# Logits from the unscaled second norm, variance by ScalarE, first gate row's floor partly on ScalarE

**Profile.** One profiled execution on the slowest core, in us unless ns is written; L12 is line 12 of the kernel. 1 busy time (PEld: TensorE's weight loads), 2 busy tenths in 40 slices (PEclk: granted clock), 3 DMA queues, 4 the chain that ended last, 5 costly groups with the idle time before them and its releaser, 6 DMA issues. The chain is left out here.

```text
span 617.3 us, 6641 instructions; the slowest of 8 cores (610.0 to 617.3 us)
## 1 busy us (share of the span) xinstructions
PE 476.0 (77%) x1934; PEld 297.3 (48%) x1934; DVE 506.7 (82%) x1129; ACT 344.2 (56%) x566; POOL 407.1 (66%) x179
## 2 busy tenths in 40 slices
PE   2489999999799797997799896787668999440026
PEld 0267777775466455554555553334334444340015
DVE  4689764342989698998898999999987998599997
ACT  2313322226789889889789798798653431330003
POOL 0546633102999787897799897999999990097000
PEclk9999999997799798999799998999988999775559
DMA  7999432202422222246345776456124430000001
GB/s 204 327 312 280 145 104 70 68 1 53 153 86 99 72 87 69 86 126 209 142 130 190 218 263 172 169 176 185 36 51 129 148 133 0 1 2 1 1 1 69
DMA packets 25384, 73.50 MB, mean 119 GB/s; under 512 B 4019, under 2 KB 4659, under 8 KB 24260
## 3 DMA queue, kind: packets, MB, share of 16 engines
q1 hardware_dynamic: 25348, 73.07, 37.8%
HBM read 71.98 MB, written 1.08 MB: 118 GB/s over the span
## 5 line engine op out<-in xcount | busy, mean ns | idle before, releaser
L956 POOL TENSOR_TENSOR vy<-u_sb,bbc 128x1024 f32<-128x1024 f32 x128 | 301.3, 2385 | 66.5 <-DVE u_sb L1083 38.3
L1093 DVE TENSOR_TENSOR_SCAN hring<-bank_pair,vy 128x512 f32<-128x512 f32 x256 | 292.5, 1202 | 22.3 <-issue 9.1
L797 ACT ACTIVATE bank_pair<-dt_sb,alog 128x512 f32<-128x512 f32 x256 | 176.3, 689 | 59.2 <-DVE hring L1093 57.5
L514 PE MATMUL bank<-tmp,idn 128*128 128x512 f32 x220 | 109.5, 622 | 2.9 <-DVE zth L1110 2.2
L500 PE MATMUL bank<-idn,hring 128*128 128x128 f32 x512 | 73.9, 291 | 47.2 <-DVE hring L1093 47.1
L407 PE MATMUL bank<-hT_part,w_parts 128*128 128x512 f32 x384 | 97.9, 409 | 6.4 <-POOL hT_part L915 5.3
L500 PEld LDWEIGHTS bank<-idn,hring 128*128 128x128 f32 x512 | 60.9, 148 | 83.7 <-DVE hring L1093 78.0
L407 PEld LDWEIGHTS bank<-hT_part,w_parts 128*128 128x128 f32 x384 | 72.4, 191 | 29.1 <-POOL hT_part L915 7.3
L773 ACT ACTIVATE tmp<-bank,ccm 128x512 f32<-128x512 f32 x110 | 74.2, 675 | 4.4 <-PE bank L500 4.4
L908 POOL TENSOR_TENSOR w_parts<-wring,w_parts 128x1024 fp32r<-128x1024 f32 x16 | 38.6, 2420 | 50.0 <-DVE w_parts L1027 28.7
L583 PE MATMUL bank<-wring,z_sb 128*128 128x512 f32 x128 | 59.3, 611 | 2.7 <-DMA wring<-in_w_out 2.7
(11 more groups left out here) (156 smaller groups left out, 514.0 us busy)
## 6 DMA issues: line engine op xcount, KB each, us to landing
wring<-in_w_in SPq DMA_DIRECT2D x32, 512.0 KB, 4.7
wring<-in_w_mod SPq DMA_DIRECT2D x32, 512.0 KB, 6.3
bbc<-b_rows SPq DMA_DIRECT2D x63, 256.0 KB, 3.8
dt_sb<-in_w_mod_cols SPq DMA_DIRECT2D x8, 1024.0 KB, 16.1
wring<-in_w_out SPq DMA_DIRECT2D x16, 512.0 KB, 4.8
vy<-in_x SPq DMA_DIRECT2D x4, 512.0 KB, 7.5
u_sb<-in_x SPq DMA_DIRECT2D x1, 1024.0 KB, 11.7
z_sb<-in_x_proj SPq DMA_DIRECT2D x1, 768.0 KB, 16.6
```

The costliest lines, as they stand in the source:

```text
L514: pe.matmul(ps[2 + tt][:], idn[:], weighed(step, tt), start=(n == 0), stop=(n == N - 1 or step == PE_SUMS - 1)).then_inc(s["acc_done"], 1)
L797: act.activation(ps[6 + i % 2][:], dt_sb[:, kt, :], ACT.Exp, scale=alog[:, kt, n:n + 1]).then_inc(s["da_ready"], 1)
L956: pool.tensor_tensor(vy[:, i % VR:i % VR + 2], u_sb[:, kt % UR:kt % UR + 2], b, ALU.mult).then_inc(s["v_ready"], 1)
L1093: dve.tensor_tensor_scan(hring[:, i % HR], ps[6 + i % 2][:], vslot(i), 0.0, ALU.mult, ALU.add).then_inc(s["scan_done"], 1)
```

**Timings so far.**

| what | value |
|---|---|
| median of 3 runs | 615.87 us (615.24 to 622.23) |
| the profiled execution's own time | 619.03 us |
| its span, slowest core (core 6) | 617.3 us (cores 610.0 to 617.3) |
| VectorE busy | 506.7 us, 82% |
| TensorE busy | 476.0 us, 77% |
| GpSimd busy | 407.1 us, 66% |
| ScalarE busy | 344.2 us, 56% |
| DMA moved | 73.50 MB, mean 119 GB/s |

**Reference program.**

```python
mod = (silu(c) @ wmod).reshape(4, 6, 1, -1)
sa, ca, ga, sb, cb, gb = (mod[:, i] for i in range(6))
ga = (2 * (ga >= 0) - 1) * maximum(abs(ga), 0.25)      # gb the same
h = layernorm(x) * (1 + ca) + sa
x = x + ga * mamba(h)
h = layernorm(x) * (1 + cb) + sb
# ffn(h):
x_norm = h * rsqrt(mean(h * h) + 1.19e-07)
logits = x_norm @ [W_res, W_pre, W_post].T             # 24 per token
H_res = sinkhorn_log(logits[:16] + base, 50 iterations, tau=0.1)
H_pre, H_post = softmax(...), softmax(...)
x = x + gb * (mix of the four streams of h by H_res, plus a branch by H_pre, H_post)
```

**Patch.** ScalarE takes |ga| and a sign (+1 or -1) of the first gate row out of PSUM, in halves, in place of one copy; VectorE takes the maximum with 0.25 and applies the sign in one pass behind the last gate. The five GpSimd passes of that row go.

The second norm is split. VectorE forms the sums of `x1` along with it, then t = (x1 - mean) * (1 + cb) in halves, and TensorE turns t instead of the finished `h2`. ScalarE sums (x1 - mean)^2 for the variance. The logits are W t times rstd plus W sb; W sb comes from eight one-column products that turn the row sb, and eight products with those columns as broadcast weights. ScalarE copies the first half of each turned tile and VectorE the second. The two tiles are written out one behind the other in VectorE's program. Four warming products ahead of the second tile's transposes go. The cut hunk adds the semaphores `mean_ready t_done sb_mm sb_ev`.

```diff
@@ -67,7 +67,6 @@
 BALANCE_ASK = 7
 WARM = (4, 12)
 SSM_AFTER = {4: (), 5: (0,), 6: (1, 2), 7: (3, 4), 8: (5, 6), **{kt: (kt - 2,) for kt in range(9, KD)}}
-FLOOR_STEPS = (54, 56, 58, 60, 62)
 
 
 class Steps:
...
@@ -211,7 +210,7 @@
         modw = [dt_sb[:, 4 * r:4 * r + 4].rearrange("p (i a) t -> p i (a t)", i=2) for r in range(4)]
         c_line = tmp[0:1, 0:2].rearrange("p a t -> p (a t)")
         junk = tmp[:, 4:6].rearrange("p a t -> p (a t)")
-        signs = [xc_sb[:, 2 * i:2 * i + 2].rearrange("p a t -> p (a t)") for i in range(2)]
+        ga_sign, gb_sign = (xc_sb[:, 2 * i:2 * i + 2].rearrange("p a t -> p (a t)") for i in range(2))
         cacc = [tmp[:, i] for i in range(2)]
         rows = dt_sb[:, 0:8].rearrange("p (r a) t -> p r (a t)", r=4)
 
@@ -219,6 +218,8 @@
         ssq = tmp[0:E + 1, 4]
 
         wbr = xc_sb[:, 12:14, 0:C]
+        sb_cols, w_sb = modc[:, 0], st[:, 2:4].rearrange("p q a b -> p (q a b)")
+        sb_ps = [ps[7][:, NL * i:NL * i + n] for i, n in enumerate((KH, NL))]
 
         def vslot(i):
             return vy[:, i % VR]
@@ -567,6 +568,22 @@
                 pe.wait_ge(s["parts_ready"], m + 1)
                 pe.matmul(ps[MOD_BANKS[m]][:], corner[:], mod_parts[:, m % 2], start=True, stop=True).then_inc(s["sum_mm"], 1)
 
+            def shift_columns():
+
+                pe.wait_ge(s["da_ready"], GK * STEPS)
+                pe.wait_ge(s["scan_done"], GK * STEPS)
+                for k in range(KH):
+                    mm = pe.matmul(sb_ps[0][:, k:k + 1], rows[0:1, 1, k * P:(k + 1) * P], corner[0:1, 0:1], start=True, stop=True)
+                mm.then_inc(s["sb_mm"], 1)
+
+            def shift_logits():
+
+                pe.wait_ge(s["sb_ev"], 1)
+                pe.wait_ge(s["ffn_in"], 16 * 2)
+                for k in range(KH):
+                    mm = pe.matmul(sb_ps[1], sb_cols[:, k:k + 1].to_broadcast([P, P]), wlg[:, k, :], start=(k == 0), stop=(k == KH - 1))
+                mm.then_inc(s["sb_mm"], 1)
+
             def project_out(kt, tiles, halves=(0, 1)):
 
                 pe.wait_ge(*w_slot_in("out", kt))
@@ -621,11 +638,12 @@
                     pe.matmul(ps[bank][:, 0:C], corner[:], mod_parts[:, 0, 0:C], start=True, stop=True)
 
             pe.wait_ge(s["ffn_in"], 16 * 3)
+            shift_columns()
             for tt in range(MT):
                 if tt:
-                    keep_warm(0, WARM[0])
-                pe.wait_ge(s["h2_done"], tt + 1)
+                    shift_logits()
                 for j in range(2):
+                    pe.wait_ge(s["t_done"], 2 * tt + j + 1)
                     bank = 4 + j
                     if tt == 0 and j == 0:
                         pe.wait_ge(s["gate_read"], MT * KD)
@@ -635,6 +653,8 @@
                         mm = pe.transpose(ps[bank][:, k * P:(k + 1) * P], h2[:, tt, (4 * j + k) * P:(4 * j + k + 1) * P], idn[:])
                     mm.then_inc(s["h2_turned"], 1)
                 for k in range(KH):
+                    if tt and k == 0:
+                        pe.wait_ge(s["sb_ev"], 2)
                     if k % 4 == 0:
                         pe.wait_ge(s["h2_ev"], 2 * tt + k // 4 + 1)
                     mm = pe.matmul(ps[6 + tt][:, 0:NL], h2T[:, k, tt * P:(tt + 1) * P], wlg[:, k, :],
@@ -780,6 +800,15 @@
 
             def copy_mod(m):
                 act.wait_ge(s["sum_mm"], m + 1)
+                if m < 2:
+
+                    half = slice(m * 512, (m + 1) * 512)
+                    if m == 0:
+                        act.wait_ge(s["gate_read"], GK * MT)
+                    act.activation(rows[:, 0, half], ps[MOD_BANKS[m]][:], ACT.Abs)
+                    own.link(act.activation(ga_sign[:, half], ps[MOD_BANKS[m]][:], ACT.Sign))
+                    act.activation(ga_sign[:, half], ga_sign[:, half], ACT.Sign, scale=2.0, bias=1.0).then_inc(s["mod_ev"], 1)
+                    return
                 act.activation(rows[:, m // 2, (m % 2) * 512:(m % 2 + 1) * 512], ps[MOD_BANKS[m]][:], ACT.Identity,
                                bias=1.0 if m // 2 == 2 else 0.0).then_inc(s["mod_ev"], 1)
 
@@ -847,17 +876,24 @@
 
             act.preload_act_table_set("natural_log_exp_and_others")
             for tt in range(MT):
+                act.wait_ge(s["mean_ready"], tt + 1)
+                if tt:
+                    act.wait_ge(s["ssq2_done"], 2 * tt)
+                act.activation(sq_out, x1[:, tt], ACT.Square, bias=mv[:, tt, 0:1], accum_out=mv[:, tt, 1:2]).then_inc(s["ssq2_done"], 1)
+                if tt:
+                    act.wait_ge(s["sb_mm"], 2)
+                    act.activation(w_sb, sb_ps[1], ACT.Copy).then_inc(s["sb_ev"], 1)
+                act.wait_ge(s["h2_turned"], 2 * tt + 1)
+                act.activation(h2T[:, 0:4, tt * P:(tt + 1) * P], ps[4][:].rearrange("p (k c) -> p k c", c=P), ACT.Copy).then_inc(s["h2_ev"], 1)
                 act.wait_ge(s["var2_ready"], tt + 1)
                 own.link(act.activation(sm[:, 1, tt:tt + 1], sm[:, 0, tt:tt + 1], ACT.Ln))
                 act.activation(sm[:, 1, tt:tt + 1], sm[:, 1, tt:tt + 1], ACT.Exp, scale=-0.5).then_inc(s["rstd2_ready"], 1)
+                if tt == 0:
+                    act.wait_ge(s["sb_mm"], 1)
+                    act.activation(sb_cols, sb_ps[0], ACT.Copy).then_inc(s["sb_ev"], 1)
                 act.wait_ge(s["h2_done"], tt + 1)
-                if tt:
-                    act.wait_ge(s["ssq2_done"], tt)
+                act.wait_ge(s["ssq2_done"], 2 * tt + 1)
                 act.activation(sq_out, h2[:, tt], ACT.Square, accum_out=Lall[:, tt, NL:NL + 1]).then_inc(s["ssq2_done"], 1)
-                for j in range(2):
-                    act.wait_ge(s["h2_turned"], 2 * tt + j + 1)
-                    act.activation(h2T[:, 4 * j:4 * j + 4, tt * P:(tt + 1) * P], ps[4 + j][:].rearrange("p (k c) -> p k c", c=P), ACT.Copy
-                                   ).then_inc(s["h2_ev"], 1)
 
 
             requests = [[(rs1, rs0, ACT.Ln, 1.0), (rs1, rs1, ACT.Exp, -0.5)], [(Eb, Pb, ACT.Exp, 1.0)],
@@ -925,7 +961,6 @@
                 g = rows[:, r]
                 if part == 0:
                     pool.wait_ge(s["mod_ev"], 2 * r + 2)
-                    pool.wait_ge(s["gate_read"], GK * MT)
                     own.mark(pool.tensor_scalar(sign, g, 0.0, 2.0, ALU.is_ge, ALU.mult))
                     return
                 pool.wait_ge(s["pool_own"], own.n)
@@ -940,8 +975,6 @@
 
             for step in range(STEPS):
                 g, n = divmod(step, N)
-                if step in FLOOR_STEPS:
-                    floor_row(0, signs[0], FLOOR_STEPS.index(step), "ga_ready")
                 if step:
                     pool.wait_ge(*b_slot_in(step))
                 else:
@@ -956,7 +989,7 @@
                     pool.tensor_tensor(vy[:, i % VR:i % VR + 2], u_sb[:, kt % UR:kt % UR + 2], b, ALU.mult).then_inc(s["v_ready"], 1)
 
             for part in range(5):
-                floor_row(3, signs[1], part, "gb_ready")
+                floor_row(3, gb_sign, part, "gb_ready")
             pool.wait_ge(s["gb_ready"], 1)
             pool.wait_ge(s["h2_done"], MT)
             pool.wait_ge(s["ask"], BALANCE_ASK)
@@ -1156,25 +1189,58 @@
             for tt in range(MT):
                 last_gate(tt)
 
+            dve.wait_ge(s["mod_ev"], 2)
+            dve.scalar_tensor_tensor(rows[:, 0], rows[:, 0], G_MIN, ga_sign, ALU.max, ALU.mult).then_inc(s["ga_ready"], 1)
             dve.wait_ge(s["xres_in"], 16)
             dve.wait_ge(s["ga_ready"], 1)
-            for tt in range(MT):
+            def take_x1(tt, half):
+
+                cols = slice(512 * half, 512 * half + 512)
+                dve.wait_ge(s["out_mm"], 2 * tt + half + 1)
+                own.link(dve.tensor_tensor(prod[:, half], ps[2 * tt + half][:], rows[:, 0, cols], ALU.mult))
+                own.mark(dve.scalar_tensor_tensor(x1[:, tt, cols], prod[:, half], 1.0, xres[:, tt, cols], ALU.mult, ALU.add,
+                                                  accum_out=st[:, tt, half, 0:1]))
+
+            def center(tt):
+
+                dve.wait_ge(s["dve_own"], own.n)
+                ts(mv[:, tt, 0:1], st[:, tt, 0, 0:1], st[:, tt, 1, 0:1], -1.0 / H, ALU.add, ALU.mult).then_inc(s["mean_ready"], 1)
+                dve.wait_ge(s["mean_ready"], tt + 1)
                 for half in range(2):
                     cols = slice(512 * half, 512 * half + 512)
-                    dve.wait_ge(s["out_mm"], 2 * tt + half + 1)
-                    own.link(dve.tensor_tensor(prod[:, half], ps[2 * tt + half][:], rows[:, 0, cols], ALU.mult))
-                    own.link(dve.tensor_tensor(x1[:, tt, cols], prod[:, half], xres[:, tt, cols], ALU.add))
-                    ins = dve.bn_stats(st[:, tt, half, :], x1[:, tt, cols])
-                own.link(ins)
-                own.link(dve.bn_aggr(mv[:, tt, :], st[:, tt].rearrange("p a b -> p (a b)")))
-                ts(sm[:, 0, tt:tt + 1], mv[:, tt, 1:2], EPS_LN, None, ALU.add).then_inc(s["var2_ready"], 1)
```

(36 more changed lines are left out.)

**Estimate beforehand.** VectorE was taken to set the scan stage's pace, and the wait for TensorE's out projection, column products and turning to lengthen the tail: 615.9 - 3 + 1 + 5 = 618.9, rounded down to 618.5 us, range 613.5 to 622.

**Effect.** New time over old: 1.0133, so slower.

The changed kernel took 625.12 us (median of 4 executions, 617.59 to 625.64) against 616.0 us of the kernel before (4 executions, 615.24 to 622.23): 1.0133 times as long, 95% interval 1.0092 to 1.0174. Put beside the kernel before a second time, it took 622.24 us against 617.89 us, ratio 1.0063 (1.0042 to 1.0084). It is slower both times, and the two intervals do not overlap: the second comparison shows about half of the first one's loss.

A forecast was written before the change was run, and what follows sets the result against it.

The forecast's parts named there:

- 3 us gained in the scan stage: Scan stage: five GpSimd passes leave, so VectorE no longer idles until GpSimd's next product; 3 us gained.
- 1 us lost there: Scan stage: ScalarE gets four more half-row activations, 0.59 us each, between decays that VectorE waits for; 1 us lost.
- 5 us lost in the tail: Tail: tile 0 waits for TensorE's turning, tile 1's second half starts 7 us later, 2 us saved behind; 5 us longer.
- Tile 1's second half was to start 7 us later: Tail: second half of tile 1's x1 starts at 530.3 instead of 523.06, behind tile 0's turning and norm.
- 2 us were to be saved: Tail, behind tile 1's x1: no bn_stats and aggregate, logits multiply while VectorE scales; the tile costs 2 us less.
- the 2.0 us forecast: Tail, after the out projection: eight one-column products on TensorE, taken as the 16 instructions of L640; 2.0 us.
- the rounding down for products of one column: Whole sum: 618.9 rounded down to 618.5 us because part of the column products may be cheaper with one column.
- ScalarE's sum of squares: Tail: logits multiply while VectorE scales, so ScalarE's sum of squares ends last; part of the 2 us saved.
- The waits for GpSimd, 4.1 us: Scan stage: VectorE sat idle 4.1 us (1.38 and 2.72) until GpSimd's next product; only 3 us counted as gained.
- ScalarE's four added activations: Scan stage: four activations of half a row, 0.59 us each, between decays VectorE waits for; 1 us lost.

The follow-up runs named there:

- the floor alone: Kernel before with only the first gate row's floor moved from GpSimd to ScalarE's Abs and two Signs and one VectorE pass: 620.58 us against 623.47 us, ratio 0.9963.

**Why the prediction was wrong.**

It forecast 618.5 us, 613.5 to 622, as a sum of three terms on the path of one core: 3 us gained in the scan stage, 1 us lost there, and 5 us lost in the tail, by which I mean the time from the last product of the out projection to the softmax part's first pass. The kernel took 625.1 us, against 616.0 for the kernel before.

**The main cause of the measured outcome, in two parts.** On every core the tail grew, on most of them from 9.8 to 15.5 us: tile 0's second norm now has to wait until TensorE has turned (transposed) the unscaled norm, behind the out projection and eight new one-column products. The scan stage gives back only 1.8 us of it. These two come to 3.9 us. In a second comparison, where no pair of cores stood apart, the changed kernel took 622.24 us against 617.89 us, slower by 0.63%, which is 3.9 us. Beyond that, in three of the four executions of the first comparison two neighbouring cores ended 7 to 9 us behind the median of the rest. The profile shows 0.81 of the full TensorE clock on such a pair from 459 to 520, with the out projection ending 5.9 and 6.1 us late and the tail 1.3 and 0.4 us longer. The fourth execution had no such pair and took 617.59 us.

**The step that failed: the time of eight cores taken as the sum on one.** The prediction followed one core at the granted clock of the kernel before and put a fall of the clock on some of the other cores at nothing, in the sum and in the range. The runs showed 5.9 us at the out projection's end and up to 1.3 us behind it for such a fall, and 7 to 9 us of the time in three executions of four. One of the first three executions of the kernel before had taken 622.23 us, 6 us over the others; which cores were late in it is not on record. The fall is no property of the changed kernel alone. In a later set the kernel before had such pairs in all of its 13 executions; in a set between, the changed kernel had none in 6, and there it was slower by 0.63% (0.42 to 0.84). Whether the change makes the fall likelier stays open, and the cause of the fall too. In the later set a kernel with the changed scan stage, and with a storage of its own for tile 0's unscaled norm, had pairs in 5 of 12 executions beside the 13 of 13, which speaks against the scan stage as the cause; the changed kernel itself was not in that set.

**The tail, forecast 5 us longer, came out 5.7 us longer.** The mechanism was right: tile 0's second norm waits for its turning, the turning waits for the out projection and the one-column products, and tile 1's first half waits behind. Tile 1's second half was to start 7 us later, and on the core read it starts 7.1 us behind the out projection's end (520.39 against 513.29), where it had started at that end. Behind it 2 us were to be saved, and 1.3 were (9.8 us before, 8.4 after). Leaving out both groups of shift products, the eight of one column and the eight that multiply the row sb by the logit weights, took the tail from 15.5 to 13.5 us, which sizes the one-column products at the 2.0 us forecast; nothing of the rounding down for products of one column came true, they took 1.94 us. Moving tile 1's `x1` ahead as well took only 0.65 us more, down to 12.9. With a storage of its own for tile 0's unscaled norm, the copies of its turned half behind the norm, and no shift products, it took 10.1 to 10.5 us on seven of eight cores, close to before. So the tail's cost is 2.0 us of one-column products and about 3.3 us of the wait for the turning; the remaining 0.4 us or so was not taken apart.

What the forecast of the tail did not see is that TensorE ran tile 1's transposes and logits at the half clock (1.97 and 3.58 us; before, at the full clock, 1.09 and 1.97 on five cores). The four warming products ahead of them are gone, but no run put them back, and the 1.90 us in which the engine idled ahead of the transposes did not bring the fall: the clock was at half from 519.2 on, while TensorE still worked. By the waits, the transposes' 0.9 us more stand on the path, since VectorE waits 1.33 us for them; the logits' do not, since ScalarE's sum of squares still ends last by 0.18 us, as forecast.

**The scan stage, forecast 3 us gained and 1 us lost, gained 1.8 us: right only because two errors cancel.** Counted in VectorE's scans, the end of the stage and the out projection gained 5.2 us, not 3. The waits for GpSimd, 4.1 us, went, and did not come back as waits for TensorE (1.0 to 2.1 us on undisturbed cores after, 1.0 to 3.4 before). ScalarE's four added activations cost 2.8 us, not 1: they come between decays, at 275 to 314, where 24 scans took 39.1 us and not 36.3. The loss stands in the kernel with the floor alone changed (39.3) and is missing in the one with the norm and the logits alone changed (36.5). Another 0.6 us was lost between the two stretches, on two cores. That the net came out near the forecast 2 us is luck. The floor alone took 620.58 us against 623.47 us beside it (0.9963), and the new norm and logits alone 628.77 us (1.0092). The product, 1.0055, is 3.4 us of 616, where 3 us were forecast. So the sum on one undisturbed core was nearly right, with two of its terms mis-sized, and the time of the slowest of eight cores did not follow from it.

**What to carry to other kernels.**

Work that another engine could do later is not free to move if its input is overwritten in place. Here the unscaled norm shared storage with the scaled one, so a pass that had run under the out projection had to wait for TensorE to have read it; look for the storage before counting on overlap. A move that shortens one chain may find a second one just as long behind it (14.4 us where 10.5 to 12 were hoped for), so two suspected costs are best taken away singly and together. A net gain that comes out as forecast can hide two terms that are both wrong: compare the same instructions of the engine that sets the pace, stretch by stretch, in the two traces. And where all cores run, the slowest sets the time: read every core's span and clock in all executions of the kernel before, and give the range room for what one of them already showed.

**What the runs showed of the hardware.**

TensorE's clock can fall on two neighbouring cores and not on the other two of their die: cores 4 and 5 had 0.81 from 459 to 520 in the changed kernel's profile, cores 6 and 7 had 1.00 from 460 to 500. Being in step is not what makes a pair fall: with the floor alone changed, core 5 was 4.8 us ahead of core 4 at the same scan (461.8 and 466.6, each from its own start), and both had 0.81 from 478 to 481; in the kernel before, pairs 0.3 us apart did not fall.

The tail's small products show the other level plainly: the same 16 instructions of 24 columns take 1.97 us at 2.4 GHz and 3.58 to 3.61 us at 1.2 GHz, and eight transposes in 128x128 take 1.09 and 1.97 us. In the changed kernel's tail the clock went to 0.50 on core 1 at 519.2, in the midst of W sb's products (518.24 to 521.00), with no pause of TensorE over 0.3 us since 513.22.

One column is hardly cheaper than 24: eight one-column products took 1.94 us, the eight logit products of 24 columns 1.97 us, both at 2.4 GHz. The 16 weight loads beside them were busy 1.86 us in both.
